# Splitting all attention weights during the recurrence, and the ternary comparisons moved from GpSimd to VectorE

**Profiler page.** One profiled execution on the slowest core, in us unless ns is written; L12 is line 12 of the kernel. 1 busy time (PEld: TensorE's weight loads), 2 busy tenths in 40 slices (PEclk: granted clock), 3 DMA queues, 4 the chain that ended last, 5 costly groups with the idle time before them and its releaser, 6 DMA issues. The chain is left out here.

```text
span 3562.6 us, 169006 instructions
## 1 busy us (share of the span) xinstructions
PE 3503.2 (98%) x71489; PEld 2345.0 (66%) x71489; DVE 3358.7 (94%) x9362; ACT 3052.4 (86%) x6657; POOL 2403.0 (67%) x2623
## 2 busy tenths in 40 slices
PE   8999999999999999999999997999999999999998
PEld 5666666666666666666666664666666666666665
DVE  9999999999999999999999998999999999999987
ACT  8999999999999999999999994777777777777775
POOL 7777777788888888777777767555555555555553
PEclk9999999999999999999999998999999999999999
DMA  2101221101110100111110010000000001000000
GB/s 90 26 26 29 58 61 51 26 26 26 26 26 26 26 25 26 26 26 26 26 26 25 25 29 28 25 25 25 25 25 25 25 25 32 31 25 25 25 8 10
DMA packets 100413, 104.36 MB, mean 29 GB/s; under 512 B 17344, under 2 KB 95052, under 8 KB 99288
## 3 DMA queue, kind: packets, MB, share of 16 engines
q1 hardware_dynamic: 99656, 93.56, 9.1%
HBM read 48.52 MB, written 17.53 MB: 19 GB/s over the span
## 5 line engine op out<-in xcount | busy, mean ns | idle before, releaser
L609 POOL TENSOR_TENSOR conv_products<-normed_features,conv_taps_by_token 128x256 f32<-128x256 f32 (+1 forms) x837 | 757.3, 919 | 481.7 <-ACT normed_features L379 340.2
L320 PE MATMUL banks<-up_centred,after_cell_features 128*32 128x336 f32 x8928 | 685.1, 446 | 3.9 <-DVE after_cell L563 3.5
L870 POOL TENSOR_TENSOR exps_of_both_halves<-scores 128x256 f32<-128x256 f32 x512 | 406.1, 817 | 284.2 <-ACT scores L1164 281.6
L320 PEld LDWEIGHTS banks<-up_centred,after_cell_features 128*32 128x32 f32 x8928 | 305.9, 109 | 296.5 <-issue 239.6
L327 PE MATMUL banks<-down,hidden_features 112*32 112x256 f32 x6696 | 421.7, 383 | 0.5 <-issue 0.3
L1164 ACT ACTIVATE scores<-scores 128x512 f32<-128x512 f32 x512 | 302.9, 625 | 87.5 <-DVE scores L1316 87.5
L442 ACT ACT_TABLE_LOAD x279 | 358.0, 1283 | 5.1
L421 ACT ACT_TABLE_LOAD x279 | 358.0, 1283 | 5.0
L658 POOL TENSOR_TENSOR conv_partial_sums<-conv_products,conv_partial_sums 128x512 f32<-128x512 f32 x279 | 358.6, 1285 | 0.0
L1316 DVE SCALAR_TENSOR_TENSOR scores<-banks,score_top 128x512 f32<-128x512 f32 x512 | 317.2, 681 | 5.9 <-PE banks L983 2.5
L294 PE MATMUL banks<-recurrent_weights,h_features 64*32 64x256 f32 x8928 | 313.8, 380 | 0.0
(11 more groups left out here) (235 smaller groups left out, 10205.4 us busy)
## 6 DMA issues: line engine op xcount, KB each, us to landing
layer_inputs<-layer_outputs SPq DMA_DIRECT2D x279, 96.0 KB, 2.0
layer_inputs<-in_x SPq DMA_DIRECT2D x280, 32.0 KB, 1.8
x_scratch<-layer_outputs SPq DMA_DIRECT2D x279, 32.0 KB, 2.2
x_tokens<-in_x SPq DMA_DIRECT2D x32, 256.0 KB, 3.0
context_features<-in_ctx SPq DMA_DIRECT2D x32, 256.0 KB, 3.7
layers_out<-x_scratch SPq DMA_DIRECT2D x32, 256.0 KB, 2.8
out<-result SPq DMA_DIRECT2D x64, 128.0 KB, 1.8
up_centred<-in_ff_up SPq DMA_DIRECT2D x4, 672.0 KB, 7.9
```

The costliest lines, as they stand in the source:

```text
L320: mm = nc.tensor.matmul(bank[group(l), b, 0:UP], xmt[:, n, group(l)], up[:, l, n, at:at + UP], start=n == 0, stop=n == HALF - 1, skip_grou ...
L609: return nc.gpsimd.tensor_tensor(prod[:, i:i + n], xnt[:, j % NRING].rearrange("p n t -> p (n t)")[:, None, :].broadcast_to([P, n, HALF * ...
L870: nc.gpsimd.tensor_tensor(psum[:, i % RING, :], pr[:, i % RING, 0:S], pr[:, i % RING, S:2 * S], ALU.add).then_inc(halves_added, 1)
```

**Timings so far.**

- median of 3 runs: 3561.28 us (3559.02 to 3563.48)
- profiled execution: 3564.33 us
- its span in the profile: 3562.6 us
- PE (TensorE) busy: 98%
- DVE (VectorE) busy: 94%
- ACT (ScalarE) busy: 86%
- POOL (GpSimd) busy: 67%
- second stage begins at: 2126 us of the span

**Computes.**

```python
for l in range(4):
    x = x + slstm_layer(ln(x, ln1_w[l]), ...)      # 256 steps in time, one after the other
    x = x + ffn(ln(x, ln2_w[l]), ff_up[l], ff_down[l])
x = layernorm(x_in + ln(x, post_w))

q, k, v = x @ Wq, *split(context @ Wkv)            # 256 x 1024 and 256 x 2048
sim = clip(where(mask, q @ k.T * SCALE, -max), -5, 5)
x = layernorm(x + softmax(sim) @ v @ Wo + bo)

def weight_quant(w):                               # 1024 x 256, for gate, up and down
    scale = 1.0 / clip(mean(abs(w)), 1e-05)
    return clip(round(w * scale), -1.0, 1.0) / scale
x = layernorm(x + bitlinear(silu(bitlinear(x, w_gate)) * bitlinear(x, w_up), w_down))
```

**Change tried.** The early work of GpSimd in the first stage is 173 pieces instead of 101: it splits key, value, query and output weights, each in 24 pieces. The split parts of value, query and output lie in buffers that the first batch will use (`scores`, `gate`); the first batch reads its weights there, and six transfers copy them to their own buffers, which the second batch and the first output projection wait for. VectorE waits for the query and value copies ahead of its first clip. The weight splits at the start of the second stage are gone, on ScalarE and on VectorE. TensorE adds up the absolute sums ahead of the value units instead of behind them. All three `below_half` comparisons move from GpSimd to VectorE: the first and the second, and the first `ternary`, into the work ahead of the first scores; the second `ternary` and the third `below_half` to the end of the first batch. The third `ternary` stays where it was.

```diff
-KEY_PARTS, FF_PARTS = 8, 8
+WEIGHT_PARTS, FF_PARTS = 8, 8
-KEY_OPS, CONTEXT_OPS = 3 * KEY_PARTS, 4 * SLOTS
-EARLY = KEY_OPS + CONTEXT_OPS + 3 * (3 * FF_PARTS - 1)
+SPLIT_WEIGHTS = ("key", "value", "query", "wo")
+WEIGHT_OPS, CONTEXT_OPS = len(SPLIT_WEIGHTS) * 3 * WEIGHT_PARTS, 4 * SLOTS
+EARLY = WEIGHT_OPS + CONTEXT_OPS + 3 * (3 * FF_PARTS - 1)
...
+    halves = [flat(k["scores"][:])[:, 4 * 2 * S:], flat(k["scores"][:])[:, 0:4 * 2 * S], flat(k["gate"][:])]
+    halves = [t.bitcast(F16) for t in halves]
+    k["parts"] = [[flat(t[:]) for t in k["key_parts"]]] + [[t[:, 0:HALF * INNER], t[:, HALF * INNER:]] for t in halves]
...
-                if i < KEY_OPS:
+                if i < WEIGHT_OPS:
+                    n = HALF * INNER // WEIGHT_PARTS
+                    w, c = divmod(i // 3, WEIGHT_PARTS)
+                    at = slice(c * n, c * n + n)
+                    raw = kept[("hidden", "scores", "gate", "sums")[w]][:].rearrange("p a n -> p (a n)")[:, at]
+                    hi, lo = [t[:, at] for t in kept["parts"][w]]
...
             load(0)
             load(1)
+            sp.wait_ge(early_done, EARLY)
+            for moved, parts, to, shape in ((query_moved, query_parts, (w_hi[0], w_lo[0]), "p h n -> p (h n)"),
+                                            (value_moved, value_parts, (w_hi[2], w_lo[2]), "p h n -> p (h n)"),
+                                            (wo_moved, wo_parts, (wo_hi, wo_lo), "p t n -> p (t n)")):
+                for n in range(2):
+                    sp.dma_start(to[n].rearrange(shape), parts[n]).then_inc(moved, DMA)
...
-            below_half(0)
             residual(0)
-            below_half(1)
-            pool.wait_ge(wo_split, 2)
...
-                    below_half(2)
...
-                if j == 0 and u in (QUARTERS, SPLIT):
-                    pe.wait_ge(w_split, 3 if u == QUARTERS else 2)
...
+                hi, lo = (first_hi, first_lo) if j == 0 else (w_hi, w_lo)
+                if j == 1 and m != 1:
+                    pe.wait_ge(query_moved if m == 0 else value_moved, 2 * DMA)
...
                 for u in range(QUARTERS):
                     unit(0, u)
-                for u in range(SPLIT, UNITS):
-                    unit(0, u)
                 pe.wait_ge(ones_ready, 2)
                 pe.wait_ge(ff_parts, 1)
                 nc.tensor.matmul(bank[:, ROWB, 0:3], onesf[:], ff_part[:], start=True, stop=True).then_inc(ff_sums, 1)
+                for u in range(SPLIT, UNITS):
+                    unit(0, u)
...
-            nc.scalar.activation(w_hi[0].rearrange("p h n -> p (h n)"), w_raw[0], ACT.Copy, scale=W_SCALE).then_inc(w_hi_done, 1)
...
-                nc.scalar.activation(wo_hi[:].rearrange("p t n -> p (t n)"), wo_raw, ACT.Copy, scale=W_SCALE).then_inc(wo_split, 1)
...
             def first_lows():
-                weight_hi(2)
-                dve.wait_ge(w_split, 1)
-                weight_lo(2)
                 dve.wait_ge(early_done, EARLY)
...
                 x1_second_norm(0)
-                dve.wait_ge(w_hi_done, 1)
-                weight_lo(0)
+                nc.vector.tensor_scalar(top[:], mask_u8, 2 * CLIP / S_SCALE, -CLIP / S_SCALE, ALU.mult, ALU.add).then_inc(const_step, 1)
+                dve.wait_ge(ff_op, 3)
+                below_half(0)
                 x1_lo(0)
...
-                dve.wait_ge(wo_split, 1)
-                nc.vector.scalar_tensor_tensor(out=wo_lo[:].rearrange("p t n -> p (t n)"), in0=wo_raw, scalar=W_SCALE,
-                                               in1=wo_hi[:].rearrange("p t n -> p (t n)"), op0=ALU.mult, op1=ALU.subtract).then_inc(wo_split, 1)
+                ternary(0)
                 for u in range(QUARTERS, SPLIT):
                     unit_lo(0, u)
+                below_half(1)
                 dve.wait_ge(const_step, 3)
+                dve.wait_ge(query_moved, 2 * DMA)
+                dve.wait_ge(value_moved, 2 * DMA)
                 for i in range(4):
                     clip(0, i)
...
-                            ternary(0)
                         if q == 2:
-                            ternary(1)
                             x1_moments(2, 0)
                             x1_centre(2)
...
                     x1_second_norm(2)
+                    ternary(1)
+                    below_half(2)
                     x1_moments(3, 0)
```

More of the change, by code:

```diff
@@ L50 @@
 SHARED = 8
-KEY_PARTS, FF_PARTS = 8, 8
+WEIGHT_PARTS, FF_PARTS = 8, 8
 PART = 2 * FF // FF_PARTS
-KEY_OPS, CONTEXT_OPS = 3 * KEY_PARTS, 4 * SLOTS
-EARLY = KEY_OPS + CONTEXT_OPS + 3 * (3 * FF_PARTS - 1)
-KEY_SCALE = 16.0
+SPLIT_WEIGHTS = ("key", "value", "query", "wo")
+WEIGHT_OPS, CONTEXT_OPS = len(SPLIT_WEIGHTS) * 3 * WEIGHT_PARTS, 4 * SLOTS
+EARLY = WEIGHT_OPS + CONTEXT_OPS + 3 * (3 * FF_PARTS - 1)
+WEIGHT_SCALE = 16.0
 def carried(nc, ctx, a):
@@ L66, in carried @@
          "post": sb("post_scale", [P, D]), "bo": sb("bo", [P, D]), "mask": sb("mask_words", [P, KT * B // 4], U32),
-         "key_hi": sb("key_weights_hi", [P, HALF, INNER], F16), "key_lo": sb("key_weights_lo", [P, HALF, INNER], F16),
+         "key_parts": [sb("key_weights_hi", [P, HALF, INNER], F16), sb("key_weights_lo", [P, HALF, INNER], F16)],
          "inputs_hi": sb("batch_inputs_hi", [P, SLOTS, 2, HALF, S], F16), "inputs_lo": sb("batch_inputs_lo", [P, SLOTS, 2, HALF, S], F16),
@@ L619, in early @@
                 room = kept["hidden"][:].rearrange("p a n -> p (a n)")
-                if i < KEY_OPS:
[L621 to L624, removed]
+                if i < WEIGHT_OPS:
[4 more added lines that the diff above has]
+                    hi, lo = [t[:, at] for t in kept["parts"][w]]
                     if i % 3 == 0:
-                        op = nc.gpsimd.tensor_scalar(hi, raw, KEY_SCALE, None, ALU.mult)
+                        op = nc.gpsimd.tensor_scalar(hi, raw, WEIGHT_SCALE, None, ALU.mult)
                     elif i % 3 == 1:
-                        op = nc.gpsimd.tensor_scalar(raw, raw, KEY_SCALE, None, ALU.mult)
+                        op = nc.gpsimd.tensor_scalar(raw, raw, WEIGHT_SCALE, None, ALU.mult)
                     else:
                         op = nc.gpsimd.tensor_tensor(lo, raw, hi, ALU.subtract)
-                elif i < KEY_OPS + CONTEXT_OPS:
-                    slot, n, low = (i - KEY_OPS) // 4, (i - KEY_OPS) // 2 % 2, (i - KEY_OPS) % 2
+                elif i < WEIGHT_OPS + CONTEXT_OPS:
+                    slot, n, low = (i - WEIGHT_OPS) // 4, (i - WEIGHT_OPS) // 2 % 2, (i - WEIGHT_OPS) % 2
                     hi, lo, raw = kept["inputs_hi"][:, slot, 1, n], kept["inputs_lo"][:, slot, 1, n], kept["context"][:, slot, n]
@@ L635, in early @@
                 else:
-                    m, c = divmod(i - KEY_OPS - CONTEXT_OPS, 3 * FF_PARTS - 1)
+                    m, c = divmod(i - WEIGHT_OPS - CONTEXT_OPS, 3 * FF_PARTS - 1)
                     part_, step = (0, c) if c < 2 else ((c + 1) // 3, (c + 1) % 3)
@@ L688, in attend_and_feed @@
     SPLIT, UNITS = 2 * QUARTERS, 3 * QUARTERS
-    W_SCALE = KEY_SCALE
+    W_SCALE = WEIGHT_SCALE
     S_SCALE = SCALE / W_SCALE ** 2
     bank = ctx.enter_context(nc.psum_tensor("banks2", [P, 8, 512], F32))
-    w_hi = [sb("query_weights_hi", [P, HALF, INNER], F16), kept["key_hi"], sb("value_weights_hi", [P, HALF, INNER], F16)]
-    w_lo = [sb("query_weights_lo", [P, HALF, INNER], F16), kept["key_lo"], sb("value_weights_lo", [P, HALF, INNER], F16)]
+    key_parts, value_parts, query_parts, wo_parts = kept["parts"]
+    w_hi = [sb("query_weights_hi", [P, HALF, INNER], F16), kept["key_parts"][0], sb("value_weights_hi", [P, HALF, INNER], F16)]
+    w_lo = [sb("query_weights_lo", [P, HALF, INNER], F16), kept["key_parts"][1], sb("value_weights_lo", [P, HALF, INNER], F16)]
+    first_hi, first_lo = [[parts[n].rearrange("p (h n) -> p h n", h=HALF) for parts in (query_parts, key_parts, value_parts)]
+                          for n in range(2)]
     wo_hi, wo_lo = sb("wo_hi", [P, APAIRS, D], F16), sb("wo_lo", [P, APAIRS, D], F16)
@@ L749, in attend_and_feed @@
                                                    sem("ff_abs_sums"), sem("ff_below_half"))
-    w_split, w_hi_done, wo_split, out_stored = sem("weights_split"), sem("weights_hi_done"), sem("wo_split"), sem("result_stored")
+    query_moved, value_moved, wo_moved, out_stored = sem("query_moved"), sem("value_moved"), sem("wo_moved"), sem("result_stored")
     result_free = sem("result_free")
@@ L765, in attend_and_feed @@
                                                           sem("zrstd_step"), sem("res_done"))
-    w_raw = [gate[:].rearrange("p a n -> p (a n)"), hf[:].rearrange("p a n -> p (a n)"),
-             pr[:, 0:4, :].rearrange("p a n -> p (a n)")]
-    wo_raw = psum[:].rearrange("p a n -> p (a n)")
     LOADS2 = 3
@@ L889, in x1_residual @@
                 nc.gpsimd.tensor_tensor(xt[:, i], x4t[:, i], xt[:, i], ALU.add).then_inc(x1_step, 1)
-            def below_half(m):
-                pool.wait_ge(ff_op, 3)
```

(25 more changed lines are left out.)

**Forecast.** It took TensorE's wait at the join and VectorE, slowest in the first batch, as limits. 6.4 + 1.7 - 0.5 + 2.3 + 1.9 - 1.5 = 10.3 us, plus about 1, gave 11 off 3561.3: 3550 us, range 3544.5 to 3555.5.

**Outcome.** The kernel needs nearly the same time, 0.32% less.

The changed kernel takes 3548.73 us (median of 9 runs, 3547.11 to 3552.51), the kernel before, measured side by side with it, 3560.02 us (9 runs). The ratio is 0.9968 with a 95% interval of 0.9959 to 0.9976: 11.3 us faster, 8.5 to 14.6 us by the interval. The forecast was 3550 us, 11 us less than before.

A forecast was written before the change was run, and what follows sets the result against it.

The forecast's parts named there:

- The wait of TensorE for the second normalisation: Join of the stages: TensorE's 6.35 us wait for the second normalisation of x1 goes, about 6.4 us off.
- The place of the sums: Join: value units come behind the sums, so the transposes follow at once; counted inside the 6.4 us.
- The clock of the query matmuls: Query units behind the join: less idling keeps up the clock, which ran at 0.79; 1.7 us off.
- 0.5 us for the comparisons that move there: Join: moved first and second comparisons, 1.2 us each, mostly fit into VectorE's waits; 0.5 us charged.
- The first batch: Second stage, VectorE slowest: first ternary operation leaves, 2.3 us off; last low part shortens, 1.9 us off; 1.5 us charged.
- 1 us for other stretched operations: Other operations stretched by the same two GpSimd comparisons get shorter: about 1 us more off.
- The 0.3 us for contention at the end of the batch: End of the first batch: perhaps 0.3 us charged for contention, beside 1.2 us for the third comparison on VectorE.
- The early operations: First stage: the 72 added early GpSimd operations fall in empty recurrence steps of 7.50 us; nothing counted.
- The feared 0.2 us a step: First stage: longer early run stretches 72 recurrence steps, costing 14 us and giving 3564 us; chance of slower 0.05.

**Why the prediction was right, and where its sizes were off.**

The main cause of the 11.3 us: GpSimd's three comparisons for the ternary weights no longer hold up operations of VectorE that TensorE waits for, at the join of the two stages and in the first batch. The weight splits that left VectorE made room for them there. With a single comparison added to GpSimd again, at the old place of the first, about 6.8 us of the 11.3 us were lost in the timing and 7.6 of 13.2 us in the trace. But no part does it alone: with only the ternary work rearranged the kernel gained 6.8 us in the timing and 6.5 us in the trace; with only the early splits and early sums 1.6 us in the timing, not clear of noise, and 3.0 us in the trace.

- **The wait of TensorE for the second normalisation (forecast 6.4 us off).** Right: the transposes of x1, the normalised input of the query matmuls, came 6.6 us earlier behind the start of the stage. The mechanism was shown from both sides. Moving GpSimd's first comparison behind the residual addition that follows it, with nothing else changed, took the normalisation's two operations from 5.9 to 0.73 us and the transposes 5.2 us forward; adding one comparison to the changed kernel stretched one of the two operations to 5.54 us, the length of the comparison beside it (5.52 us). It is the second of the two that is held, in the kernel before too, and not the first as the forecast may be read: the first takes 0.41 us. The held operation is not slowed in proportion, it ends 0.14 us behind the comparison. The Trainium skill, SBUF — State Buffer, section "Who interferes with whom", says that the port pair that VectorE shares with GpSimd is an exclusive lock for a whole instruction, and that a VectorE tensor_scalar in a two-port mode needs it. The 5.54 us beside 5.52 us agree with that.
- **The place of the sums (counted inside those 6.4 us).** Right: TensorE adds up the weight sums ahead of the value matmuls, so VectorE gets them in time; its work on the mean weights stands ahead of the normalisation in its list. With the sums put back behind the value matmuls the transposes came 1.35 us later and the first clip 3.0 us later; the other 1.6 us are the query matmuls at a granted clock of 0.80 instead of 1.00. The timing had a gain of 7.4 us instead of 11.3 us, with intervals that overlap.
- **The clock of the query matmuls (forecast 1.7 us), less 0.5 us for the comparisons that move there.** The clock term was right in size, though the forecast gave no working for it: from the first query matmul to the first of the scores the kernel before took 8.60 us at a granted clock of 0.79, the changed one 6.83 us at 1.00, 1.8 us less. The whole way from the transposes to the first clip became shorter by 2.3 us, 12.29 against 9.95 us, and not by 1.2 us. Two things made the difference. The transposes themselves had run at half speed too, which the forecast left out: 1.09 against 0.60 us, and the wait behind them fell from 1.67 to 1.47 us. And of the 0.5 us only 0.1 us was paid: the first comparison and the first ternary operation fell wholly into time in which VectorE waited, and behind the second comparison the first clip came 1.05 us after the first matmul of the scores instead of 0.94 us.
- **The first batch (forecast 2.3 + 1.9 - 1.5 us, and 1 us for other stretched operations: 3.7 us).** Right in its terms, 0.6 us too low: from the first clip to the third ternary operation 44.27 us became 40.00 us, 4.3 us off. The first ternary operation left (2.34 us), the last low part of the attention output, which had run beside GpSimd's third comparison, fell from 2.58 to 0.69 us, and the third comparison cost VectorE 1.29 us. The 0.3 us for contention at the end of the batch were not paid: the second ternary operation takes 2.35 us there, where it had 2.83 us beside GpSimd's additions. This gain comes from the ternary work alone: the kernel with only that rearranged needed 40.08 us for the same stretch.
- **The early operations (forecast: free).** Not contradicted. The feared 0.2 us a step did not come. With 72 such operations added alone, the kernel took 1.0 us more, with an interval from 2.1 us less to 4.3 us more. The lengths of the steps point to about 0.02 us each, 1.4 us in all, but steps that carry early work in every kernel differ by up to 0.028 us between traces.

So that the kernel gained 11.3 us for a forecast of 11 us is partly luck: the join and the first batch gave 13.2 us in the traces, 2 us more than forecast, and the whole kernel showed less than that. Of the distance, 0.9 us lies behind the third ternary operation, where both kernels run the same program and the traces differ by as much; the rest is inside the interval of the timing, 8.5 to 14.6 us, and its cause is open. The time itself, 3548.7 us for a forecast of 3550 us, is also helped by the kernel before, which took 3560.0 us beside it instead of the 3561.3 us that the forecast started from.

What the forecast did not see is that the parts need each other. With the ternary work alone rearranged, only 2.3 us were won ahead of the first clip: the low split of the query weights (2.29 us), the preparation of the mask values for the scores (1.29 us, held by a GpSimd addition) and the comparison (1.27 us) stood ahead of the low part of x1, TensorE was idle for 4.53 us and came back at half speed. The early splits and sums alone won 2.6 us there, because the stretched normalisation still held the transposes. Together they won 8.9 us in the trace: both waits are gone, and with them the fall of the clock.

One thing was moved and not removed. At the end of the first batch VectorE still is the engine that all wait for, with 3.6 us of the moved work in its way. TensorE's longest wait there, by the view of who waited for whom, of the changed kernel:

```profile
PE banks L1054 <- DVE x_quant L1375: 5.4, 1, 5.4
```

It was 2.1 us before. Another place for that work was not tried.

**What to carry to other kernels.**

When an operation of VectorE takes several times its usual length, look at what GpSimd does beside it: if both end together, try moving or removing GpSimd's operation. That can pay even where VectorE then has to do the work, if VectorE is the faster at it (1.28 us against 5.52 us here). Count what hangs on the same instruction in all engines before expecting a gain from one of them: of two waits that cover the same time, removing either shows little, and here the clock of TensorE added its full gain only when the idle time ahead of the transposes was gone too. Preparation put into the slack of an earlier, long stage cost nothing that could be told from noise here, but over many steps a few hundredths of a microsecond each are worth a timing of their own.

**What the runs showed of the hardware beyond the forecast.**

- GpSimd's comparison of 128 x 2048 float32 into bfloat16 took 5.43 us with nothing of VectorE's stretched beside it and 5.52 us beside the held normalisation, VectorE's 1.28 us, over four times faster for the same operation.
- The hold goes both ways. GpSimd's addition of 128 x 512 elements took 1.27 us in the kernel with only the splits and sums early, and 3.23 to 3.27 us in kernels where a split of VectorE, 2.3 us long with both inputs in SBUF, had started just ahead of it; in the changed kernel it took 2.34 us, starting 0.06 us behind VectorE's comparison of 1.28 us. In the same way two comparisons took 12.99 us together beside a split, instead of 11 us.
- Not every stretched operation ends with GpSimd's. The last low part of the first batch, with both inputs in SBUF, took 2.58 us in the kernel before and ended at 2188.78 us, 1.2 us ahead of GpSimd's comparison, which ran from 2184.36 to 2189.97 us. Without that comparison it took 0.69 us.
- VectorE's operations that read PSUM and one operand in SBUF were not held: the low parts of the queries took 0.68 to 0.69 us beside a running comparison of GpSimd, as without one.
- Two short idle times of TensorE close together were followed by a lower clock where one was not. With 1.21 us idle ahead of the transposes and 2.13 us behind them (the comparison moved behind the residual addition) the query matmuls began at full speed (0.38 us a pair) and fell to 0.63 us a pair 0.9 us later; with 1.21 and 1.41 us (the sums behind the value matmuls) they began at half speed; both had a granted clock of 0.80 on average. With no idle time ahead of the transposes and 1.47 us behind them, in the changed kernel, it stayed at 1.00.
